# Attention layers without a normalised copy of x: the image scale moves to modes and softmaxed scores

### Which function is being tuned?

```python
def _gn(v, G=32, eps=1e-5):            # B_, H_, W_, C_ = B, T, H, W
    g = v.reshape(B_, H_, W_, G, C_ // G)
    m, s = mean(g, (1, 2, 4)), var(g, (1, 2, 4))
    return ((g - m) / sqrt(s + eps)).reshape(v.shape)

def _forward(x, ...):                  # layer 0; layer 1 has the same shape
    xa = x.reshape(B * T, 1, H, W)
    xa_n = _inorm(xa, norm_g[0], norm_b[0])       # per image: (xa - mean) * rsqrt(var + eps) * g + b
    k = _fno_layer(xa_n, wK, wKs, bKs, (H // 2, W // 2))
    q = _fno_layer(xa_n, wQ, wQs, bQs, (H // 2, W // 2))
    v = _fno_layer(xa_n, wV, wVs, bVs, (H, W))
    scores = einsum('bhtd,bhsd->bhts', qs, ks) / sqrt(d)
    out = einsum('bhts,bhsd->bhtd', softmax(scores), vs)
    projd = _fno_layer(out, wP, wPs, bPs, (H, W))
    attention = _inorm(projd + xa, norm_g[1], norm_b[1])
    ...                                            # two more _fno_layer, two norms
```

### What does the change do?

The copy `FF` of the normalised x is no longer made. Group norm for layers 0 and 1 is written in four quarters of eight images, each counted in `xn_ready`; transform, store and transposed load read `XA`. Only `S0` is formed, and no offset. VectorE evicts the modes and multiplies them by `S0` on the way (four banks in place of two); the softmaxed scores are multiplied by `S0` of the image they weigh. The head factors become a function, called in layer 0 between the image statistics and their round, in layer 1 before the group norm. The counts of `gn_ready` change with it.

```diff
@@ -401,10 +401,16 @@
                     eight = at(o, [[NP_, 8], [1, 128]])
                     nc.vector.tensor_tensor(eight, eight, at(BI + 8 * q, [[1, 8], [0, 128]]), add).then_inc(S["xp2_raw"], 1)
                 return
-            dst = X3 if k == 3 else XA
-            link(nc.vector.tensor_tensor(at(dst, img), at(XR, img), at(MN, grp), sub), dve, "dve")
-            nc.vector.tensor_tensor(at(dst, img), at(dst, img), at(RS, grp), mult).then_inc(S["gn_ready"], 1)
-            dve.wait_ge(S["gn_ready"], min(k + 1, 3))
+            if k < 2:
+                img, grp = [[128, 8], [4, 32], [1, 4]], [[0, 8], [1, 32], [0, 4]]
+                for q in range(4):
+                    x, g = XR + 1024 * q, XA + 1024 * q
+                    link(nc.vector.tensor_tensor(at(g, img), at(x, img), at(MN, grp), sub), dve, "dve")
+                    nc.vector.tensor_tensor(at(g, img), at(g, img), at(RS, grp), mult).then_inc(S["xn_ready"], 1)
+                dve.wait_ge(S["xn_ready"], 4 * (k + 1))
+                return
+            link(nc.vector.tensor_tensor(at(X3, img), at(XR, img), at(MN, grp), sub), dve, "dve")
+            nc.vector.tensor_tensor(at(X3, img), at(X3, img), at(RS, grp), mult).then_inc(S["gn_ready"], 1)
 
         def image_stats(dve, src, n0, n1, st=ST):
             for j, n in enumerate(range(n0, n1)):
@@ -502,9 +508,11 @@
                 sp.dma_start(sb[:, VW:VW + 2 * NQ], io["vw"][L]).then_inc(S["weights_loaded"], 16)
                 sp.dma_start(sb[0:32, VF:VF + 128], io["vf"][L]).then_inc(S["weights_loaded"], 16)
 
-                sp.wait_ge(S["xn_ready"], 4 * (L + 1))
-                sp.dma_start(scratch_xn.ap().rearrange("n h w -> h n w"), at(FF, [[128, NI], [1, 128]])).then_inc(S["xn_stored"], 16)
-                sp.wait_ge(S["xn_stored"], 16 * (L + 1))
+                for q in range(4):
+                    sp.wait_ge(S["xn_ready"], 4 * L + q + 1)
+                    sp.dma_start(scratch_xn.ap()[8 * q:8 * q + 8].rearrange("n h w -> h n w"), at(XA + 1024 * q, [[128, 8], [1, 128]])).then_inc(S["xn_stored"], 16)
+                sp.wait_ge(S["xn_stored"], 64 * (L + 1))
+                sp.wait_ge(S["sel_cast"], 1)
                 for quarter in range(4):
                     sp.dma_start(at(XT, [[32, 128], [1, 32]], 32 * quarter, 32 * quarter + 32), scratch_xn.ap()[:, :, 32 * quarter:32 * quarter + 32]).then_inc(S["xt_loaded"], 16)
 
@@ -567,7 +575,7 @@
             load_weights(1)
             for u in range(2, NU):
                 load_blocks(u)
-            sp.wait_ge(S["gn_ready"], 3)
+            sp.wait_ge(S["gn_ready"], 1)
             load_weights(2)
             for c in (3, 4):
 
@@ -769,9 +777,6 @@
                     k = L * NU + u
                     act.wait_ge(S["g_psum"], k + 1)
                     nc.scalar.activation(sb[:, GG + u * 512:GG + u * 512 + 512], bank[u % 2][:, :], ACT.Copy).then_inc(S["g_ready"], 1)
-                for u in range(4):
-                    act.wait_ge(S["x2_psum"], L * 4 + u + 1)
-                    nc.scalar.activation(at(X2 + 8 * u, [[NI, NX2], [1, 8]]), pat(2 + u % 2, 0, [[1, NX2], [NX2, 8]]), ACT.Copy).then_inc(S["x2_ready"], 1)
                 act.wait_ge(S["a_form"], L + 1)
 
                 act.wait_ge(S["g_ready"], NU * (L + 1))
@@ -932,19 +937,17 @@
                         pe.wait_ge(S["g_ready"], k - 1)
                     for j in range(4):
                         n = 4 * u + j
-                        last = mm(bank[u % 2][:, 128 * j:128 * j + 128], sb[:, FF + 128 * n:FF + 128 * n + 128], cst(C_FA, 128), start=True, stop=True)
+                        last = mm(bank[u % 2][:, 128 * j:128 * j + 128], sb[:, XA + 128 * n:XA + 128 * n + 128], cst(C_FA, 128), start=True, stop=True)
                     last.then_inc(S["g_psum"], 1)
                 pe.wait_ge(S["g_ready"], NU * (L + 1))
 
 
                 for u in range(4):
-                    if u >= 2:
-                        pe.wait_ge(S["x2_ready"], 4 * L + u - 1)
                     for j in range(8):
                         for ri in range(2):
                             for half in range(2):
                                 o = GG + (8 * u + j) * 128 + 64 * ri
-                                last = mm(bank[2 + u % 2][64 * half:64 * half + 64, NX2 * j:NX2 * j + NX2], sb[:, o:o + 64],
+                                last = mm(bank[2 + u][64 * half:64 * half + 64, NX2 * j:NX2 * j + NX2], sb[:, o:o + 64],
                                           cst((C_X21, C_X22)[ri] + NX2 * half, NX2), start=ri == 0, stop=ri == 1, skip_group_check=True)
                     last.then_inc(S["x2_psum"], 1)
 
@@ -1229,7 +1232,7 @@
             ck = lambda col, n, hi=128: sb[0:hi, CK + col:CK + col + n]
             whole_round(pe, "pe", 32)
             pe.wait_ge(S["k_loaded"], 16)
-            pe.wait_ge(S["gn_ready"], 3)
+            pe.wait_ge(S["gn_ready"], 1)
             for u in range(16):
                 if u >= 2:
                     pe.wait_ge(S["g3_ready"], u - 1)
@@ -1306,34 +1309,40 @@
             def after(n):
                 dve.wait_ge(S["dve_order"], n)
 
-            v.memset(sb[:, ROOT:ROOT + 1], -0.5).then_inc(S["root_set"], 1)
-            v.memset(sb[:, EPSC:EPSC + 1], EPS).then_inc(S["eps_set"], 1)
-            dve.wait_ge(S["x_loaded"], 64)
-            for L in range(NL):
-                group_norm(dve, L)
-                dve.wait_ge(S["params_loaded"], 80)
-                dve.wait_ge(S["consts_loaded"], 16)
-                image_stats(dve, XA, 0, NI).then_inc(S["stats_taken"], 1)
-                whole_round(dve, "dve", 32)
-                affine(dve, L, P_G, P_B, 32, S0, C0)
-                for g in range(4):
-                    scale_images(XA, FF, 8 * g, 8 * g + 8, S0 + 8 * g, C0 + 8 * g).then_inc(S["xn_ready"], 1)
-
-
+            def head_factors(L):
 
                 hp = lambda p: sb[:, HP + L * HROW + p:HP + L * HROW + p + 8]
                 R = lambda r, n=8: sb[:, r:r + n]
-                row = lambda p: sb[:, PR + L * PROW + p:PR + L * PROW + p + 32]
+                table = lambda p: sb[:, PR + L * PROW + p:PR + L * PROW + p + 32]
                 L_(v.scalar_tensor_tensor(R(R_GO), hp(HP_QS), 64.0, hp(HP_KS), mult, mult))
                 for r, w00, ws, bs in ((R_Q0, HP_Q00, HP_QS, HP_BQ), (R_K0, HP_K00, HP_KS, HP_BK)):
                     L_(v.tensor_tensor(R(r), hp(w00), hp(ws), add))
                     L_(v.scalar_tensor_tensor(R(r), R(r), par(L, P_B), hp(bs), mult, add))
                 L_(v.scalar_tensor_tensor(R(R_CT), R(R_Q0), 64.0, R(R_K0), mult, mult))
                 L_(v.tensor_tensor(R(R_SS), hp(HP_PS), hp(HP_VS), mult))
-                L_(v.tensor_tensor(R(R_TMP, 32), row(P_P00), row(P_PS), add))
-                L_(v.tensor_tensor(R(R_TMP, 32), R(R_TMP, 32), row(P_BV), mult))
+                L_(v.tensor_tensor(R(R_TMP, 32), table(P_P00), table(P_PS), add))
+                L_(v.tensor_tensor(R(R_TMP, 32), R(R_TMP, 32), table(P_BV), mult))
                 L_(v.tensor_reduce(sb[:, D0:D0 + 1], R(R_TMP, 32), AX.X, add))
                 L_(v.tensor_tensor(sb[:, D0:D0 + 1], sb[:, D0:D0 + 1], par(L, P_BP), add))
+
+            v.memset(sb[:, ROOT:ROOT + 1], -0.5).then_inc(S["root_set"], 1)
+            v.memset(sb[:, EPSC:EPSC + 1], EPS).then_inc(S["eps_set"], 1)
+            dve.wait_ge(S["x_loaded"], 64)
+            for L in range(NL):
+                if L:
+                    head_factors(L)
+                group_norm(dve, L)
+                image_stats(dve, XA, 0, NI).then_inc(S["stats_taken"], 1)
+                if L == 0:
+                    dve.wait_ge(S["params_loaded"], 80)
+                    dve.wait_ge(S["consts_loaded"], 16)
+                    head_factors(L)
+                whole_round(dve, "dve", 32)
+                L_(v.tensor_scalar(sb[:, S0:S0 + 32], sb[:, RS:RS + 32], par(L, P_G), None, mult))
+                for u in range(4):
+                    dve.wait_ge(S["x2_psum"], L * 4 + u + 1)
+                    v.tensor_tensor(at(X2 + 8 * u, [[NI, NX2], [1, 8]]), pat(2 + u, 0, [[1, NX2], [NX2, 8]]), at(S0 + 8 * u, [[0, NX2], [1, 8]]), mult).then_inc(S["x2_ready"], 1)
+                dve.wait_ge(S["x2_ready"], 4 * (L + 1))
 
 
                 one = lambda o: sb[:, X2 + NI * o:X2 + NI * o + NI]
@@ -1342,8 +1351,6 @@
                 L_(v.tensor_scalar(one(3 * KJ), one(3 * KJ), cst(C_MASK + 1, 1), None, mult))
                 L_(v.tensor_tensor(one(KJ), one(3 * KJ), one(0), sub))
                 L_(v.tensor_tensor(one(2 * KJ), one(3 * KJ), one(0), add))
-
-                dve.wait_ge(S["xn_stored"], 16 * (L + 1))
 
                 for ri in range(2):
                     v.tensor_scalar(at(TG + 128 * ri, [[256, KU - 1], [32, 4], [1, 32]]), at(X2 + NI * (4 * KJ + KU * ri), [[NI, KU - 1], [0, 4], [1, 32]]), 2.0, None, mult)
@@ -1374,6 +1381,7 @@
                 L_(v.tensor_reduce(sb[:, DV:DV + 8], at(SC, cs), AX.X, add))
```

(3 more changed lines are left out.)

### What does the profiler show before the change?

How to read it: one execution, slowest core, us unless ns; L and a number is a source line. 1 busy time by engine, 2 the same in 40 slices (tenths; PEclk the granted TensorE clock), 3 DMA queues, 4 the chain that set the end, 5 groups by cost and what they waited for, 6 DMA issues and landing times.

```text
span 1036.3 us, 20701 instructions; the slowest of 8 cores (1024.3 to 1036.3 us)
## 1 busy us (share of the span) xinstructions
PE 756.2 (73%) x8412; PEld 543.1 (52%) x8412; DVE 590.0 (57%) x1603; ACT 263.0 (25%) x639; POOL 388.0 (37%) x512
## 2 busy tenths in 40 slices
PE   0147799999986017779999996139599999379566
PEld 0145476689875016475669886113144444259564
DVE  3876768857588585948866679561021111624342
ACT  0022102223665203201223566302011111153000
POOL 5872338825534892508863644310000000410000
PEclk9986899989895559989999995569799999689888
DMA  8029111120000006821100000179422200127861
GB/s 215 4 82 125 41 33 49 44 72 2 2 2 1 0 0 117 96 53 40 48 21 2 3 2 1 15 202 198 118 67 66 68 1 2 37 47 146 162 123 29
DMA packets 84524, 60.47 MB, mean 58 GB/s; under 512 B 49032, under 2 KB 69676, under 8 KB 84300
## 3 DMA queue, kind: packets, MB, share of 16 engines
q1 hardware_dynamic: 84429, 59.14, 26.7%
HBM read 47.30 MB, written 8.86 MB: 54 GB/s over the span
## 4 chain that ended last, share of the span: by engine, by line
PE 54%; DVE 27%; ACT 6%; issue 4%; SPq 3%; DMA 3%; POOL 2%; DVEq 0%; ACTq 0%
PE bank L1174 5%; PE bank L1062 5%; PE bank L1192 4%; PE bank L1029 4%; DVE columns L1360 3%; DVE columns L416 3%; PE bank L1269 3%; PE bank L1251 3%; PE bank L1007 3%; PE bank L1131 3%; PE bank L1041 3%; DVE low_columns L389 2%; SPq L564 2%; DVE low_columns L411 2%; DMA x_rows<-scratch_x 2%
## 5 line engine op out<-in xcount | busy, mean ns | idle before, releaser
L694 POOL TENSOR_TENSOR columns<-columns 128x128 f32<-128x128 f32 (+1 forms) x272 | 121.1, 447 | 74.9 <-DVE columns L1410 72.8
L1410 DVE TENSOR_TENSOR columns<-bank,columns 128x384 f32<-128x384 f32 (+1 forms) x272 | 126.3, 536 | 16.5 <-PE bank L1029 16.4
L1621 DVE SCALAR_TENSOR_TENSOR columns<-bank,columns 128x512 f32<-128x512 f32 x40 | 26.1, 688 | 141.0 <-ACT columns L879 141.0
L1174 PE MATMUL bank<-x_rows,up_mats 120*128 120x512 f32 x160 | 77.7, 629 | 32.5 <-DMA x_rows<-scratch_x 32.5
L596 POOL TENSOR_TENSOR columns<-columns 128x132 f32<-128x132 f32 (+4 forms) x76 | 62.3, 820 | 101.4 <-DVE columns L1460 91.5
L333 PE MATMUL bank<-low_columns 128*128 128x8 f32 (+2 forms) x72 | 16.0, 343 | 104.5 <-DVE low_columns L389 58.7
L751 POOL MEMSET columns<- 128x12544 f32 x1 | 10.6, 10551 | 202.8 <-DVE low_columns L1626 202.8
L333 PEld LDWEIGHTS bank<-low_columns 128*128 128x128 f32 x72 | 14.3, 278 | 106.6 <-DVE low_columns L411 47.2
L1174 PEld LDWEIGHTS bank<-x_rows,up_mats 120*128 120x128 f32 x160 | 29.9, 197 | 75.0 <-issue 59.9
L1029 PE MATMUL bank<-columns,low_columns 96*128 96x384 bf16 (+1 forms) x272 | 63.5, 330 | 6.3 <-DVE columns L1410 2.0
L706 POOL TENSOR_TENSOR low_columns<-low_columns 128x8 f32<-128x8 f32 (+1 forms) x32 | 64.0, 2004 | 9.6 <-DVE low_columns L362 7.3
(11 more groups left out here) (203 smaller groups left out, 1571.5 us busy)
## 6 DMA issues: line engine op xcount, KB each, us to landing
x_rows<-scratch_x SPq DMA_DIRECT2D x24, 418.8 KB
columns<-in_w3r SPq DMA_DIRECT2D x12, 520.0 KB, 11.7
columns<-in_w3i SPq DMA_DIRECT2D x12, 520.0 KB, 13.4
columns<-scratch_xb SPq DMA_DIRECT2D x32, 192.0 KB
scratch_xn<-columns SPq DMA_DIRECT2D x2, 2048.0 KB, 10.2
columns<-scratch_xn SPq DMA_DIRECT2D x8, 512.0 KB, 11.4
low_columns<-in_w3r SPq DMA_DIRECT2D x4, 520.0 KB, 11.6
low_columns<-in_w3i SPq DMA_DIRECT2D x4, 520.0 KB, 13.4
```

Of the source, the lines that this page charges most:

```text
L694: nc.gpsimd.tensor_tensor(form(1), form(0), form(1), add).then_inc(S["comb_ready"], 1)
L1174: mm(bank[k % 4][:, :], up_mats[0:3 * RX, 128 * shifts:128 * shifts + 128], at_part(x_rows, BLK * (k % (2 * NB)) + 3 * shifts, [[NP_, 4], ...
L1410: v.tensor_tensor(sb[:, o:o + n], bank[(0, 1, 2, 7)[c % 4]][:, 0:n], sb[:, x:x + n], mult).then_inc(S["bx_ready"], 1)
```

### How fast was the old version?

| what | us |
|---|---|
| median of 3 runs | 1037.84 (1036.3 to 1039.27) |
| the profiled execution's own time | 1038.08 |
| its span on the slowest core | 1036.3 (cores 1024.3 to 1036.3) |
| busy over the span: TensorE, VectorE, GpSimd, ScalarE | 756.2, 590.0, 388.0, 263.0 |

### Faster or slower?

New time over old: 0.9836, so faster.

The changed kernel takes 1021.64 us (1017.63 to 1023.47, 4 runs) against 1038.46 us: ratio 0.9836, 95% interval 0.9802 to 0.9870, 16.8 us faster.

The account below looks back on a forecast made before the run. One engine at a time bounds each attention layer's head, VectorE's scaled copy delaying layer 0's modes. Gains of 12.4, 9.3 and perhaps 1 us, against an added 0.43 us pass per layer, were put at 22 together: 1016 us, between 1009 and 1022.

Parts of the forecast that it names:

- sum for the heads: Ahead of the scores: modes 12.4 us earlier in layer 0, 9.3 in layer 1, perhaps 1 us from unbroken modes.
- the sum for layer 0: Head of layer 0: 44.2 + 3.5 + 9 + 0.6 gives modes at 57.3 us against 69.74, 12.4 earlier.
- The modes without a break: Mode transform, both layers: no longer waits for evictions between its quarters, worth perhaps 1 us in all.
- Layer 1: Head of layer 1: 377.4 + 2.4 + 9 + 0.6 gives modes at 389.4 us against 398.75, 9.3 earlier.
- The step that failed: Score stage: one more pass of 0.43 us per layer for the new factor; GpSimd's products should not hold it.
- The rival, GpSimd's weight products as the last wait: Score stage: products and their splitting hold it where it is now, giving about 1041 us; slower had chance 0.02.

### Why the prediction held, and where its sum was off

The main cause of the gain is the copy that VectorE no longer makes between the second statistics round and the row transform. With the copy put back alone the kernel took 1044.49 us instead of 1021.64, and the heads of the two layers (from the first group statistic, or the end of layer 0, to the first score product) grew by 16.8 and 7.2 us, to 74.2 and 67.6.

That the time lies in the forecast range is in part luck: 1021.64 us is 0.36 under its upper end, two of the four executions lie above that, and the forecast itself was 1016. Too small a sum for the heads and a loss behind them that was not foreseen partly cancel. The forecast also gave 0.96 to "faster"; the gain of 1.6% is clear of the noise, but below the 2% from which a kernel is called faster here, so it counts as "same", to which 0.02 was given.

- **Direction, and the sum for layer 0: right, a little low.** The forecast had the modes 12.4 us earlier, because the transform would run in one piece behind the statistics. They came 14.0 us earlier (medians: 57.1 us after the first group statistic before, 43.1 after). The statistics did stay on the path, and the head factors (small constants per attention head) did move onto it.
- **The modes without a break: undersized.** For the modes without waits between quarters the forecast allowed 1 us in both layers. From the first mode matmul to the first score product layer 0 went from 18.8 to 14.3 us and layer 1 from 15.5 to 13.4: 6.6 us. Part of it is a gap that the forecast took for waits on evictions. TensorE stood idle 0.8 to 3.7 us in the midst of the modes of layer 0 and 0.3 to 1.0 in layer 1, in each layer after the same instruction on every core, with the 2 MB store of the normalised x running or just landed; the medians, 2.9 and 0.7, are 3.5 of the 6.6 us. With that store held back in the changed kernel to where it stood before, the gap of layer 0 came back (0.8 to 2.1 us) though with four banks for the modes no eviction made TensorE wait, and layer 0 lost 1.4 us of the head; the gap of layer 1 did not come back. The rest of the 6.6 us was not taken apart by a run.
- **Layer 1: oversized.** The forecast had the modes of layer 1 9.3 us earlier; measured from the end of layer 0 it was 6.1. The quartered group norm took 11.6 us instead of 9.4; its passes took 1.2 to 2.3 us each while GpSimd's weight products ran, and no run shows whether these slowed it. The transform took 10.2 us where 9 were allowed: its first 5.4 us ran at a granted clock of 0.50. The head factors cost 2.4 us, as forecast.
- **The step that failed: that nothing behind the head would change but one pass of 0.43 us per layer.** Ahead of the scores the change won 26.7 us, more than the 22 forecast. The scores themselves then went from 27.2 to 32.6 us in layer 1, on every core, and from 29.7 to 31.1 in layer 0 (medians). On the slowest core TensorE is idle for 4.5 us before the scores of layer 1, the granted clock falls to 0.50, and 15.1 us of matmuls ran at it; before the change the clock fell there too, after 5.8 us of idleness, but was back after 2.8. With five extra matmuls that fill the idle stretch the clock stayed at 1.00, the stage took 27.2 us on all cores in both layers, and the kernel took 1013.64 us. So 8 us of the gain had gone to the clock, net of what that kernel lost further on. The Trainium skill, "TensorE: Matmul & The Clock Gate", section "What's actually happening", puts it so: "the default state is throttled, and activity releases the throttle." The traces agree as far as half clock after the idle stretch and full clock where the stretch was filled; but 15.1 us of score matmuls went by before full clock came back.
- **The rival, GpSimd's weight products as the last wait: did not happen.** In the kernel with the extra matmuls GpSimd split the products at the same place behind the modes (its last subtraction ends 11.4 us after the first mode matmul of layer 1 with and without the extra work), and the scores still took 27.2 us.
- **What stays open.** Behind the scores of layer 1 the changed kernel takes 596.4 us against 591.9. Of the 4.5 us, 2.8 lie in the rest of layer 1, 0.42 of them the added pass. That stretch goes along with the clock in the traces: it takes 218.4, 221.2 and 226.4 us (before, after, with the extra matmuls) with 51.1, 57.7 and 67.8 us at half clock, worked out from its granted clock (medians). No run took this apart, nor what lies behind layer 1. Nor was it tried why the clock comes back after 2.8 us of the same matmuls in one kernel and after 15.1 in the other.

### What carries over to other kernels?

A scaled copy that several engines wait for can go if the scale can be multiplied in where the data is already small: here the multiplication rides on an eviction that had to be made anyway. When work is taken out ahead of a stage, read the granted clock of that stage too: what starts earlier may start with TensorE at half clock, and then part of the gain is lost where nothing was changed. A few matmuls into an unused bank during the idle stretch are a cheap way to measure that loss, and here they also made the kernel 8 us faster.

### What was not expected of the hardware?

TensorE can stand idle with no wait in the program, and the traces point to the fetch of its instructions. All eight cores paused after the same 136th instruction of the modes of layer 0 (0.8 to 3.7 us before, 0.8 to 2.1 with the store held back). The Trainium skill, "Runtime: NRT & Kernel Launch", section "Instruction fetch mechanics", says that the sequencer fetches its instructions in blocks over a DMA queue of its own and that crossing a block is mostly hidden. The traces agree on the queue: their DMA packets show 16 KB blocks of kind "instruction" on queue 8, and each of the 28 pauses amid the modes, over all kernels measured here and both layers, ends 1.3 to 1.6 us after such a block has landed. That it is mostly hidden does not hold here, where up to 3.7 us showed.

With the store's place changes the time at which the block comes. In layer 0 its transfer starts 3.9 to 5.4 us after the first mode matmul in the kernel before, 2.5 to 3.6 with the store held back, and 0.9 to 1.6 in the changed kernel, where the store was over and two cores paused, for 0.06 us at most (with the extra matmuls two cores, for 0.2 and 0.4). In layer 1 with the store held back it starts ahead of the modes, and no core paused although the store ran. So a store that runs does not by itself make a pause, and how it delays the block is not shown.

A stretch that gains clock can be followed by one that loses it: with the scores at 1.00 throughout, a later part of layer 1 on core 0 ran at 0.74 in two windows of 10 us where it had been at 1.00, and that part of the layer took 226.4 us instead of 221.2 (medians). That the first brought about the second is not shown.
